# First addresses read from sorted keys in SBUF, blank sums written by ScalarE, chunks prepared three ahead, and a tail that mixes by identity products

## The edit

- `first_order` (the sort of set 0) no longer has two steps of set 1 at the end of each stretch. They come later: `SORT_AHEAD`, the steps of set 1 done before round 0, goes from 64 to 104. Setting up some constants moves from the head into three waits for a turn.
- For chunk 0 the addresses are read from the sorted keys in SBUF as soon as part 0 of set 0 is sorted, and turned ahead of the last turn of part 1. `prepare(0)` and `find_ended(0)` run four steps before the sort's end.
- The blank sums (128x12740) were one copy on GpSimd ahead of the gather; now seven copies on ScalarE behind turned keys.
- At the border of the sets chunks are prepared three ahead, not two: chunk 18 in round 16, not 19. Buffers of prepared data are three, with one key buffer in place of two.
- The tail multiplied the kept sums and added `x` on VectorE (seven operations a group), and added the fresh part on GpSimd. Now GpSimd multiplies both kept and fresh sums, TensorE adds `x` and the kept part in PSUM by two products with the identity, and VectorE adds the fresh part from PSUM (two operations a group).
- The final scales of blocks 0 to 55 are made in the last round, the others after it.

```diff
-SORT_AHEAD = 64
-FILL = 2
+SORT_AHEAD = 104
+PREPS = 3
+ROW_SETS = 5
+BLANKS = 7
+FINAL = ((0, 56), (56, BLOCKS))
...
 def prepared_in(r):
-    if r + 2 < FIRST_CHUNK[1] + 2:
+    if r + 2 < FIRST_CHUNK[1] + PREPS:
         return r + 2
     h, n = set_of_round(r)
-    c = FIRST_CHUNK[h] + n + 2
+    c = FIRST_CHUNK[h] + n + PREPS
     return c if h == 1 and c < CHUNKS else None
...
-    for steps in stretches(0):
-        ahead += steps + short[:FILL]
-        short = short[FILL:]
+    ahead += [step for steps in stretches(0) for step in steps]
...
@@ gpsimd
-            pool.wait_ge(blank_row_ready, 2)
-            pool.tensor_copy(sums.rearrange("p (b w) -> p b w", w=ROW),
-                             blank_row[:, :].unsqueeze(1).to_broadcast([P, BLOCKS, ROW])).then_inc(sums_blank, 1)
-            pool.wait_ge(sums_blank, 1)
+            pool.wait_ge(sums_blank, BLANKS)
...
-                pool.wait_ge(prep_copied, c + 1)
+                pool.wait_ge(*((prep_copied, c + 1) if c > 0 else (first_dst_copied, 1)))
...
-            pool.wait_ge(dens_ready, 1)
             for g in range(GROUPS):
+                blocks = slice(g * GB, (g + 1) * GB)
+                pool.wait_ge(dens_ready, 1 if blocks.stop <= FINAL[0][1] else 2)
+                pool.wait_ge(tail_in[kept_load[g]], 16 * loads_in[kept_load[g]])
+                pool.tensor_tensor(kept_at[g][:, :, 1:WIDTH], kept_at[g][:, :, 1:WIDTH],
+                                   kept_scale[:, blocks].unsqueeze(2).to_broadcast([P, GB, FEAT]), ALU.mult).then_inc(kept_scaled, 1)
...
-                pool.wait_ge(pooled_ready, g + 1)
-                pool.wait_ge(x_mixed, g + 1)
-                pool.tensor_tensor(mixed[g % Z], mixed[g % Z], x_at[g], ALU.add).then_inc(resid_ready, 1)
@@ scalar
             for n, step in enumerate(turnings(first_order)):
+                if n == len(turnings(first_order)) - 1:
+                    act.wait_ge(first_dst_turned, 1)
+                    act.activation(gather_at[0][:, :], prep_ps, ACT.Copy).then_inc(first_dst_copied, 1)
                 copy_turned(*step)
...
+                if table_upto(n) == len(BATCHES) and blank_from <= n < blank_from + BLANKS:
+                    many = BLOCKS // BLANKS
+                    at = (n - blank_from) * many * ROW
+                    act.activation(sums[:, at:at + many * ROW].rearrange("p (b w) -> p b w", w=ROW),
+                                   blank_row[:, :].unsqueeze(1).to_broadcast([P, many, ROW]), ACT.Copy).then_inc(sums_blank, 1)
@@ tensor, behind the last round
+            for g in range(GROUPS):
...
+                for ps, blocks in tail_banks(g):
+                    pe.matmul(ps, lhsT=ident[:, :], rhs=x_at[g][:, blocks, :], start=True, stop=False)
+                    last = pe.matmul(ps, lhsT=ident[:, :], rhs=kept_at[g][:, blocks, 1:WIDTH], start=False, stop=True)
+                last.then_inc(x_mixed, 1)
@@ vector
+            def read_first_dst():
+                after_last(0, 0)
+                dve.tensor_scalar(dst_r[:, :], rows[0][1][0:T, 0:P].bitcast(I32), DST_MASK, None, ALU.bitwise_and)
+                dve.drain()
+                dve.tensor_copy(dst_f[:, :], dst_r[:, :])
+                dve.drain().then_inc(first_dst_ready, 1)
...
             for n, step in enumerate(first_order):
...
+                if n == len(first_order) - 4:
+                    prepare(0, 0)
+                    find_ended(0)
+                if done[0][0] == all_steps and done[0][1] < all_steps and not first_read:
+                    read_first_dst()
+                    first_read = True
...
-            prepare(0, 0)
-            find_ended(0)
             place_slots(0)
             prepare(1, 1)
...
+                if r == ROUNDS - 1:
+                    dve.wait_ge(sums_added, slots_upto(r) + 2 * BATCH)
+                    compare_maxes(0)
...
+                    if r == ROUNDS - 1 and b == 3:
+                        join_shares(0)
...
-            def mix_x(g):
...
-                for c in range(GB):
-                    block = g * GB + c
-                    ins = dve.scalar_tensor_tensor(x_at[g][:, c, :], kept_at[g][:, c, 1:WIDTH], kept_scale[:, block:block + 1],
-                                                   x_at[g][:, c, :], ALU.mult, ALU.add)
-                ins.then_inc(x_mixed, 1)
...
+            def join(g):
+                dve.wait_ge(pooled_ready, g + 1)
+                dve.wait_ge(x_mixed, g + 1)
+                for ps, blocks in tail_banks(g):
+                    here = mixed[g % Z][:, blocks, :]
+                    dve.tensor_tensor(here, here, ps, ALU.add)
+                dve.drain().then_inc(resid_ready, 1)
...
-            mix_x(0)
-            for g in range(GROUPS):
-                if g + 1 < GROUPS:
-                    mix_x(g + 1)
-                dve.wait_ge(resid_ready, g + 1)
-                if g > 0:
-                    scale_and_shift(g - 1)
+            compare_maxes(1)
+            join(0)
+            measure(0)
+            join_shares(1)
+            for g in range(1, GROUPS):
+                join(g)
+                scale_and_shift(g - 1)
                 measure(g)
             scale_and_shift(GROUPS - 1)
```

More of the change, by code:

```diff
@@ L103, in check_shapes @@
         assert n == 0 or lo >= n * T
+    assert FINAL[0][1] % GB == 0 and FINAL[0][1] <= (SET_ROUNDS[1] - 1) * T - SET_TILES[1] - 1
     assert BLOCKS % GB == 0 and GROUPS % 2 == 0 and all(batches_of(r) % 2 == 0 for r in range(ROUNDS))
@@ L299, in graph_attention @@
         eps_col = sb("eps_col", [P, 1])
-        k3 = [sb(f"k3_{k}", [T, 3, P], I32) for k in range(2)]
+        k3 = sb("k3", [T, 3, P], I32)
         node_f = sb("node_f", [T, 3, P])
@@ L360, in graph_attention @@
         kept_den, kept_max = sb("kept_den", [P, BLOCKS]), sb("kept_max", [P, BLOCKS])
-        fresh_max, top_max, kept_scale, fresh_scale, inv_den, none = (
-            spread[:, :, :].rearrange("p a b -> p (a b)")[:, k * P:k * P + BLOCKS] for k in range(6))
+        fresh_max, top_max, kept_scale, fresh_scale = (buf[:, GB * FEAT:GB * FEAT + BLOCKS] for buf in late_keys)
+        none, inv_den = top_max, fresh_max
         stats = sb("stats", [P, GB, 6])
@@ L422, in table_upto, with tail_banks @@
             return min(len(BATCHES), 8 + n)
+        def tail_banks(g):
+            for k, blocks in enumerate((slice(0, 4), slice(4, GB))):
+                many = blocks.stop - blocks.start
+                yield end_bank[2 * (g % 2) + k][:, 0:many * FEAT].rearrange("p (c f) -> p c f", f=FEAT), blocks
         block = ctx.enter_context(nc.Block())
@@ L487, in _ @@
                 load_x(g, tail_in[0])
-            for c in range(2, FIRST_CHUNK[1]):
+            for c in range(1, FIRST_CHUNK[1]):
                 load_chunk(c)
@@ L780, in turn_prep @@
                 pe.wait_ge(prep_done, c + 1)
-                if c > 0:
-                    pe.wait_ge(prep_copied, c)
+                pe.wait_ge(*((prep_copied, c) if c > 0 else (first_dst_copied, 1)))
                 if rounds:
@@ L820, in choose_rows @@
                 pe.nop(nofuse=True)
-                for k in range(WINDOW):
-                    last = pe.matmul(rows_ps, lhsT=row_f[k][:, :], rhs=chosen[r % 2][:, k, :], start=k == 0, stop=k == WINDOW - 1)
+                h, n = set_of_round(r)
+                for m in range(n - WINDOW + 1, n + 1):
+                    last = pe.matmul(rows_ps, lhsT=row_f[(FIRST_CHUNK[h] + m) % ROW_SETS][:, :], rhs=chosen[r % 2][:, m % WINDOW, :],
+                                     start=m == n - WINDOW + 1, stop=m == n)
                 last.then_inc(rows_chosen, 1)
@@ L920, in _, with set_windows, set_places, set_blocks @@
             dve.tensor_tensor(flips[:, :], signs[:, 1:], signs[:, 0:LOG_ROWS], ALU.mult)
[L921 to L925, removed]
+            def set_windows():
+                for k in range(ROW_SETS):
+                    dve.memset(row_f[k][:, :], 0.0)
+                for k in range(WINDOW):
+                    dve.memset(drop_x[k][:, :], 0.0)
+                dve.tensor_scalar(base_rows[:, :], iota_row[:, 0:T], float((WINDOW - 1) * T), float(P), ALU.add, ALU.mult)
+                dve.tensor_scalar(base_cols[:, :], iota_row[0:1, 0:T], float((WINDOW - 1) * T), float(ROW), ALU.add, ALU.mult)
+            def set_places():
+                for m in range(WINDOW):
+                    for k in range(WINDOW):
+                        dve.tensor_scalar(window_at[:, m, k:k + 1], part_idx[0:T, :], float((k - m + WINDOW - 1) % WINDOW * T), None, ALU.add)
+            def set_blocks():
+                for k in range(LOG_BIG, LOG_KEYS + 1):
+                    for n in range(BIG[1]):
+                        dve.memset(block_signs[:, k - LOG_BIG, n:n + 1], float(flip_of(k, n)))
+                dve.drain()
+                dve.tensor_scalar(block_signs[:, 0, :], block_signs[:, 0, :], signs[:, LOG_ROWS:], None, ALU.mult)
+                dve.drain()
             def build_keys(h):
@@ L1083, in sort_step @@
```

(46 more changed lines are left out.)

141 lines of the change are left out of this document (61 added, 80 removed).

## What the kernel has to compute

```python
src, dst = ...            # 100000 random pairs in both directions and 12500 self loops
row, col = src, dst
messages = x[col]                                # one row of the table for each edge
g = (messages @ W_gate.T + b_gate)[:, 0]
h = messages @ W_lin.T + b_lin
e = jnp.exp(g - segment_max(g, row)[row])
attn = e / (segment_sum(e, row) + 1e-16)[row]
pooled = segment_sum(attn[:, None] * h, row)
out = layernorm(x + pooled @ W_out.T + b_out)    # (12500, 128)
```

## Baseline

| | |
|---|---|
| time, median of 3 runs | 2586.03 us (2581.63 to 2586.87) |
| profiled execution, its own time | 2590.55 us |
| its span | 2588.7 us |
| busy: PE, DVE, ACT, POOL | 47%, 66%, 25%, 64% |
| chain that ended last | POOL 55%, issue 21%, DVE 17%, PE 5% |
| gather, L564 on POOL | x1661, mean of one 961 ns, 1596.8 us busy, and 505.0 us of issue between them |
| first and last gather start | 231.5 and 2380.2 us |
| the table's store in the DMA line | about 135 to 184 us |
| DVE busy in 2500 to 2520 us | 18.54 us of 20 |
| PE granted clock, mean, and in 2500 to 2589 us | 0.617, and 0.50 |

### One profiled run, no edit

One profiled execution on the slowest core, in us unless ns is written; L12 is line 12 of the kernel. 1 busy time (PEld: TensorE's weight loads), 2 busy tenths in 40 slices (PEclk: granted clock), 3 DMA queues, 4 the chain that ended last, 5 costly groups with the idle time before them and its releaser, 6 DMA issues.

```text
span 2588.7 us, 29156 instructions
## 1 busy us (share of the span) xinstructions
PE 1219.9 (47%) x5733; PEld 1064.7 (41%) x5733; DVE 1715.4 (66%) x6933; ACT 656.1 (25%) x2151; POOL 1669.4 (64%) x1715
## 2 busy tenths in 40 slices
PE   5711455555555454565545434444543444454620
PEld 4511344544444444454434434434443443344610
DVE  9998776777678776576745645654554565455687
ACT  3300222322322232104223213212321321231115
POOL 1004777777777777763777777777777777776034
PEclk8655555556556556676666666665666666566665
DMA  3022222222222222231222222222222222222232
GB/s 129 1 101 51 52 54 54 54 53 54 54 54 54 53 63 55 55 127 44 56 55 55 56 54 55 55 55 55 55 55 54 55 55 55 54 54 80 73 93 78
DMA packets 92093, 156.61 MB, mean 60 GB/s; under 512 B 29177, under 2 KB 61285, under 8 KB 91415
## 3 DMA queue, kind: packets, MB, share of 16 engines
q0 software_dynamic: 53152, 110.66, 19.1%
q1 hardware_dynamic: 38040, 43.90, 5.0%
q10 hardware_dynamic: 732, 0.20, 0.0%
HBM read 134.36 MB, written 20.28 MB: 60 GB/s over the span
## 4 chain that ended last, share of the span: by engine, by line
POOL 55%; issue 21%; DVE 17%; PE 5%; DVEq 1%; DMA 0%; ACT 0%; ACTq 0%; POOLq 0%
POOL ring L564 55%; DVE nodes_sb L1139 5%; DVE first_keys L1030 3%; DVE first_keys L1031 3%; PE bank L852 2%; DVE spread L1134 1%; DVE shift L1256 1%; PE bank L833 1%; PE bank L822 1%; DVE ring L1238 1%; DVE stats L1244 1%; DMA ring<-node_table,gather_at 0%; PE bank L795 0%; DVE late_keys L1031 0%; DVE late_keys L1030 0%
## 5 line engine op out<-in xcount | busy, mean ns | idle before, releaser
L564 POOL DMA_INDIRECT ring<-node_table,gather_at x1661 | 1596.8, 961 | 561.4 <-issue 505.0
L852 PE MATMUL bank<-ring,spread 128*128 x3712 | 771.8, 381 | 406.6 <-DVE nodes_sb L1139 327.9
L852 PEld LDWEIGHTS bank<-ring,spread 128*128 128x128 f32 x3712 | 690.4, 282 | 481.7 <-issue 480.9
L1134 DVE TENSOR_SCALAR spread<-iota_row,places 128x128 f32<-128x128 f32 x1856 | 553.6, 299 | 369.9 <-PE bank L852 346.9
L1139 DVE SCALAR_TENSOR_TENSOR nodes_sb<-nodes_sb,drops,bank 128x130 f32 x1856 | 647.1, 349 | 5.4 <-issue 3.6
L651 ACT ACTIVATE ring<-ring,weights 128x129 f32<-128x129 f32 x1664 | 497.4, 394 | 3.3
L669 ACT ACTIVATE weights<-bank 128x40 f32<-128x40 f32 x42 | 8.6, 204 | 1026.5 <-PE bank L816 1026.5
L1104 DVE TENSOR_TENSOR_SCAN run_max<-pen,bank 40x128 f32<-40x128 f32 x42 | 17.3, 412 | 354.7 <-PE bank L802 354.7
L795 PE MATMUL bank<-ended,ones 40*128 40x40 f32 x376 | 87.5, 404 | 197.5 <-DVE ended L984 197.5
L795 PEld LDWEIGHTS bank<-ended,ones 40*128 40x128 f32 x376 | 81.9, 318 | 206.8 <-issue 206.8
L802 PE MATMUL bank<-ident,ring 128*40 128x128 f32 x42 | 16.1, 384 | 252.9 <-DMA ring<-node_table,gather_at 252.9
(11 more groups left out here) (162 smaller groups left out, 1070.5 us busy)
## 6 DMA issues: line engine op xcount, KB each, us to landing
ring<-node_table,gather_at POOLq DMA_INDIRECT x1661
ring<-kept_sums SPq DMA_DIRECT2D x14, 455.0 KB, 5.4
node_table<-ring SPq DMA_DIRECT2D x1, 6347.7 KB
nodes_sb<-in_x SPq DMA_DIRECT2D x10, 625.0 KB
kept_sums<-nodes_sb SPq DMA_DIRECT2D x2, 2600.0 KB, 8.3
ring<-in_x SPq DMA_DIRECT2D x10, 448.0 KB, 6.0
out<-ring SPq DMA_DIRECT2D x10, 448.0 KB
k<-sorted_keys SPq DMA_DIRECT2D x126, 20.0 KB
```

What stands on the lines that cost most here:

```text
L564: pool.indirect_dma_start(out=chunk_rows[c % RING][:, t, :], out_offset=None, in_=table[:, :], in_offset=bass.IndirectOffsetOnAxis(ap=gath ...
L852: last = pe.matmul(tile_ps(slot), lhsT=spread[:, slot, :], rhs=ring[:, bass.ds(got[slot], ROW)], start=True, stop=True)
L1134: return dve.tensor_scalar(spread[:, slot, :], iota_row[:, :], places[r % 2][:, t:t + 1], None, ALU.is_equal)
```

## Timing with the edit

The edit saved 2.7% of the run time.

The changed kernel takes 2515.9 us (median of 4 executions, 2508.6 to 2521.4) against 2586.45 us before, a ratio of 0.9729 (95% interval 0.970 to 0.9759): 70.5 us faster. The profiled execution took 2513.34 us, its span is 2511.5 us, 77.2 us less than before.

The account below looks back on a forecast made before the run. The prediction took GpSimd's gather to bound the kernel from 231.5 to 2380.2 us, 1661 descriptors' issues of 961 ns. Start, border and tail: 2586 - 30 - 44 - 18 = 2494 us, between 2472 and 2520.

Parts of the forecast that it names:

- the gather's start: Gather's first start, at 231.5 us before: an earlier start, less late addresses for chunk 2, was to win net 30 us.
- the border of the sets: Gather's one long wait, 46.9 us for chunk 18's addresses: with them ready in round 16, 44 us were to be won.
- the tail: Behind the gather's end: near 10 us over 14 groups from VectorE's mixing, 8 us more from scales; 18 us in all.
- The way to a slower kernel that it feared: VectorE late in first rounds withholds addresses chunk after chunk, low-clock identity products pace the tail: 2595 us; slower: 0.02.
- the addresses read in SBUF: Start of the gather: chunk 0's addresses need some 3 us, so it could start near 211 us, 20 us earlier.
- the 40 steps moved out: About 40 steps of set 1, 0.7 us each, leave the stretch ahead of the gather: perhaps 14 us more.
- the 5 us: Round 0 starts hardly earlier behind the moved steps, so chunk 2's addresses, made in it, may come some 5 us late.
- should keep the ring free: Border of the sets: rounds in between run at their own pace and leave the gather free buffers; part of the 44 us.
- the 1691 ns of the shift: VectorE's tiny shift in the tail: looks like waiting for GpSimd's operation, and its 1691 ns may stay.
- making scales early: Tail: final scales made in the last round were to win 8 us.

## Review

### Why the prediction was right and where it missed

**The whole.** Forecast were 2494 us within 2472 to 2520; measured are 2515.9 us. The direction is right, and each of the three sources counted on (the gather's start, the border of the sets, the tail) gave time. But the sum was 92 us and 70.5 came: the time lies 4 us inside the range's upper end, and the prices of the steps were off. The way to a slower kernel that it feared did not come: VectorE withheld addresses once, 18.95 us, and not chunk after chunk, and the identity products ran at a granted clock of 1.00 (in 2450 to 2475 us).

**The main cause.** The kernel is faster because the chain of 1661 gather instructions on GpSimd ends 54.5 us earlier (its last starts at 2325.7 us and not 2380.2) and the tail behind it costs 22.7 us less (185.8 us and not 208.5). Of the first, the earlier start of the gather is worth 23 us net, and preparing chunks three ahead at the border of the sets is worth 24 us: with it alone undone the kernel took 2546.1 us, 0.9822 of before and not 0.9729. The second, the tail, is the mixing: with the mixing of before put back the kernel took 2536.1 us, 20 us more, and from the last gather to the end it took 208.5 us, as before.

**The start of the gather, forecast at 30 us net.** The prediction took 20 us from the addresses read in SBUF and 14 us from the 40 steps moved out, less 5 us of waiting in round 0 (29 us, said as 30). The first gather did start 42.1 us earlier (189.4 and not 231.5), more than counted, but not by those shares: part 0 of set 0 was sorted 20.5 us earlier (187.3 and not 207.8), and the read from SBUF brought 6.9 us, as without it the gather started at 196.3 us. The rest stood where the blank copy and the loads of keys had been; no run takes it alone. The step that failed is the 5 us: the gather waited 18.95 us for chunk 2's addresses, because round 0 had its weights at 293.1 us (292.5 before) although the sort ended earlier. The prediction had seen that the steps would stand there; it had missed that VectorE would also wait 11.4 us for chunk 1's keys, now in the one key buffer and loaded behind three loads of x. With those keys loaded first round 0 came 14.2 us earlier, and the group of shorter executions took 6 us less (9 us when each time is taken against the kernel before on the same chip). Net the start gave 23 us, 42.1 less 18.95.

**The border of the sets, forecast at 44 us.** This is the largest miss. The prediction took the wait of 46.9 us as time to be won and said that the rounds in between "should keep the ring free". They did not: with addresses at hand the gather ran on and stopped three chunks later, 21.2 us, for a buffer that round 22 still had to sum. Rounds at their own pace take 41 us here (weights at 1156.0, 1197.7, 1239.0, 1280.3), and the gather can be only five buffers ahead. With chunks prepared two ahead again the kernel took 2546.1 us, so the part was worth 24 us, and the long wait shrank by 25.7 us.

**The tail, forecast at 18 us.** 22.7 us came, for other reasons than given, so that the two numbers are near each other is luck. The prediction held that the 1691 ns of the shift "may stay"; it fell to 243 ns, since GpSimd's addition that ran beside it is gone (in the kernel before's last two groups, with nothing of GpSimd beside it, it had taken 167 ns), and that is 20.3 of the 34 us won in VectorE's operations. It also counted 8 us for making scales early, which brought nothing with the mixing of before (208.5 us from the last gather to the end with and without them), and nothing against it: the products that GpSimd then starts in the last round hold VectorE's one-hot operations, 1.45 us in place of 0.28, and the last round takes 38.5 us and not 25.1. Holding the products back until the round's end changed nothing (2514.5 us), because they then hold the small operations of the last scales.

**What the prediction did not have at all.** Moving the 40 steps of set 1 behind the gather's start put 42 short steps of VectorE, two-input operations in SBUF without a gap between them, beside the gather. A single gather instruction can then be held for that whole stretch, 28.85 us; five of seven profiles of kernels with this stretch show it. A kernel of which only the number of steps ahead was set to 64 had executions at 2493.8 and 2497.2 us and at 2521.3 and 2523.5 us, the profiled one of these with such an instruction; with a gap of 0.10 us behind each short step all five lay within 2502.7 to 2505.9 us. The changed kernel's four executions fall in two pairs, at 2511 and 2520 us: by this account the long instruction costs it 9 us, as most of it falls into the wait for chunk 2's addresses. That can also be why reading the first addresses from SBUF, which left the last gather at the same 2325.7 us, still shows in the median (2529.6 us without it): it leads the gather further ahead and hides more of the long instruction. For these two kernels no execution with the long instruction was profiled, so both are inferred from the times and from the other profiles.

**What stays open.** Which executions get the long instruction is not shown; the profile of the changed kernel has the same gapless steps and none, though a gather instruction starts 0.26 us behind the first of them there too, against 0.22 to 0.48 us in the five that were held. The parts do not add up exactly either, as each undone part moves the waits of the others.

### What to carry to other kernels

A long wait on the engine that sets the pace is not the time to be won: ask which resource stops it next (here the fifth buffer), and take the distance to that. Work moved off the path into "idle" time has to be read for what it runs beside: two-input VectorE operations in SBUF, back to back, can hold a GpSimd instruction for as long as they last, and GpSimd's elementwise products hold VectorE's short operations one by one; moving such work only moves the price. When executions of one kernel fall in two levels, look at the longest single instruction of the engine in the chain before explaining the median.

### What the runs showed of the hardware

A gather instruction of GpSimd (945 ns in the median) was held 28.85 us beside 84 back-to-back operations of 0.42 us, and 6.80 us beside one of 20; it ended both times 0.90 us behind the start of an operation with one SBUF input. Beside the same 84 operations 21 gather instructions of another profile took 1.03 us each. The Trainium skill, "SBUF — State Buffer", section "Who interferes with whom", says that VectorE instructions with two SBUF inputs contend with GpSimd instructions that read SBUF, and the long instructions agree with it so far. It also tells of a probe in which such operations did not stall a DMA issued by GpSimd; here the indirect DMA, which takes its offsets from SBUF, was held, and for many VectorE instructions and not for one. The measurement decides.

TensorE's granted clock in the tail (columns: window, us, then busy us and instructions of PE, PEld, DVE, ACT and POOL, granted clock, DMA share, GB/s):

```profile
2415.00:2450.00 35.00, 23.30 (x79) 16.40 (x80) 29.77 (x99) 2.15 (x5) 10.15 (x7) 0.69 0.44 132
2450.00:2475.00 25.00, 17.93 (x46) 7.79 (x45) 21.00 (x100) 17.95 (x48) 16.89 (x11) 1.00 0.32 93
```

It stood at 0.50 (1.2 GHz) from 2500 us on before, when TensorE had nothing to do there; with the identity products it is 1.00 (2.4 GHz) in 2450 to 2475 us. The eight products of one group take 3.2 us there (2460.66 to 2463.90), less than the 4.4 us that a group takes, and VectorE waited for them 0.2 us in the whole tail, so they never set the pace.
